# Two-layer transformer on eight cores: the first normalisation's modulation in two steps, unread products and smaller first loads

## The edit

Each call of `columns` ends with an increment of `made`; `finish_rest` is the gate arithmetic of `finish`. The first block now finishes only the shift and the scale of its normalisation (two VectorE operations); the other four vectors are copied by ScalarE at the block's end, and the gate arithmetic is done by VectorE at the start of the attention block. The two halves of the affine step are applied by ScalarE and VectorE, one each. The load of the exponential's table and the rounding of three constants to bf16 move to the attention block, the latter from ScalarE to GpSimd. TensorE gets unread products of 128x256: 23 ahead of the first transposes, 2 and 7 behind the two halves of the transposes back. The query and key weights are loaded in two pieces, those of groups 0 and 1 ahead of the constants, and no longer multiplied by the softmax scale, which the exponential applies. The lines that wait for loads move accordingly.

```diff
 class Modulation:
+    def multiply_in_two(self, pe):
+        pe.wait_ge(self.loaded, self.all_loaded)
+        pe.wait_ge(self.silu_ready, 1)
+        self.columns(pe, 0, 2)
+        self.columns(pe, 2, 6)
+
+    def finish_first(self, ve):
+        ve.wait_ge(self.made, 2)
+        ve.tensor_copy(self.mod[:, 0:1], self.psum[:, 0:1]).then_inc(self.first_ready, 1)
+        ve.tensor_scalar(self.mod[:, 1:2], self.psum[:, 1:2], 1.0, None, ALU.add).then_inc(self.first_ready, 1)
+
+    def keep_rest(self, act):
+        act.copy(self.mod[:, 2:6], self.psum[:, 2:6]).then_inc(self.step, 1)
+
+    def finish_rest(self, ve):
+        mod, sign, size, step = self.mod, self.sign, self.size, self.step
+        ve.wait_ge(step, 1)
...
 def add_layernorm
-                act.wait_ge(scales_ready, 1)
+                act.wait_ge(*scales_ready)
             if not by_vector:
-                for c in range(2):
-                    back_ready.wait(act, c + 1)
-                    act.activation(dst[:, tokens(c)], back[c][:, 0:CH], ACT.Identity, bias=add, scale=mul)
+                back_ready.wait(act, 1)
+                act.activation(dst[:, tokens(0)], back[0][:, 0:CH], ACT.Identity, bias=add, scale=mul)
+            last.get("scalar", lambda e: None)(act)
...
             between("vector", ve)
-            if by_vector:
-                for c in range(2):
+            if scales_ready is not None:
+                ve.wait_ge(*scales_ready)
+            for c in range(2):
+                if by_vector or c == 1:
                     back_ready.wait(ve, c + 1)
                     ve.tensor_scalar(dst[:, tokens(c)], back[c][:, 0:CH], mul, add, ALU.mult, ALU.add)
...
 def add_causal_attention
+                if g == 0 and s == 0:
+                    pe.wait_ge(*start["rounded"])
                 for bank in score_banks(s):
                     mm = pe.matmul(ps[:, bank, tile], k["ident_bf"], k["causal_bf"], start=False, stop=True, skip_group_check=True)
...
             def before():
-                pe.wait_ge(start["loaded"], start["loaded_count"])
+                pe.wait_ge(*start["qk"][0])
                 project_queries(0)
...
-                act.activation(pT[:, (g * HG + h) % NPT, kind * T:kind * T + w], exp_bank(n)[:, 0:w], ACT.Exp).then_inc(exp_ready, 1)
+                act.activation(pT[:, (g * HG + h) % NPT, kind * T:kind * T + w], exp_bank(n)[:, 0:w], ACT.Exp, scale=SCALE).then_inc(exp_ready, 1)
...
             def before():
+                load_table(act, k, ACT.Exp)
+                act.wait_ge(*start["const"])
                 for g in range(2):
                     round_queries(g)
...
             def before():
+                start["vector"](ve)
+                ve.wait_ge(*start["const"])
                 stack_queries(0)
...
             pool.memset(negmax[:], 0.0).then_inc(zeroed, 1)
+            start["gpsimd"](pool)
...
 def load_first
             sp.dma_start(wmod0[:], a["wmod0"]).then_inc(mod_loaded[0], 16)
+            wqk0 = a["wqk0"].rearrange("p (m g n) -> p m g n", m=2, g=NG)
+            sp.dma_start(wqk[0][:, :, 0:2, :], wqk0[:, :, 0:2, :]).then_inc(qk_loaded[0], 16)
             sp.dma_start(const[:, P:], a["const"][:, P:]).then_inc(const_loaded, 16)
-            sp.dma_start(wqk[0][:], a["wqk0"].rearrange("p (m g n) -> p m g n", m=2, g=NG)).then_inc(attn_loaded[0], 16)
+            sp.dma_start(wqk[0][:, :, 2:, :], wqk0[:, :, 2:, :]).then_inc(qk_loaded[1], 16)
...
-        def round_constants(act):
-            act.wait_ge(x_loaded, 32)
-            act.wait_ge(const_loaded, 16)
+        def round_constants(pool):
+            pool.wait_ge(x_loaded, 32)
+            pool.wait_ge(const_loaded, 16)
             for i, n in enumerate(("ident", "causal", "future")):
-                act.copy(const_bf[:, i, :], k[n])
+                pool.tensor_copy(const_bf[:, i, :], k[n]).then_inc(const_rounded, 1)
...
 def prepare_attention(pool)
-            pool.wait_ge(attn_loaded[0], 48)
-            pool.tensor_scalar(wqk[0][:, 0], wqk[0][:, 0], SCALE, None, ALU.mult)
...
 the first normalisation
+                    def begin_tensor(pe):
+                        pe.wait_ge(fixed_ready, 1)
...
-                                  scales_ready=mod0.ready, next_act=ACT.Exp,
-                                  first={"sync": lambda sp: load_first(sp, wmod0), "scalar": begin_scalar, "vector": prepare_constants, "gpsimd": prepare_attention},
-                                  middle={"tensor": mod0.multiply, "vector": mod0.finish, "scalar": round_constants})
+                                  scales_ready=(mod0.first_ready, 2),
+                                  first={"tensor": begin_tensor, "sync": lambda sp: load_first(sp, wmod0), "scalar": begin_scalar, "vector": prepare_constants, "gpsimd": prepare_attention},
+                                  middle={"tensor": mod0.multiply_in_two, "vector": mod0.finish_first}, last={"scalar": mod0.keep_rest},
+                                  idle_products=(23, 0, 2, 7))
```

More of the change, by code:

```diff
@@ L70, with __init__ @@
 class Modulation:
-    def __init__(self, nc, ctx, name, c, wmod, mod, loaded, psum, c_loaded=None):
+    def __init__(self, nc, ctx, name, c, wmod, mod, loaded, psum, c_loaded=None, kept=None):
         self.c_loaded, self.all_loaded = c_loaded or (loaded, 32), 16 if c_loaded else 32
@@ L78, in __init__ @@
         sb = lambda n, w: ctx.enter_context(nc.sbuf_tensor(f"{name}_{n}", [P, w], F32))
-        self.sil, self.sign, self.size = sb("silu", 1), sb("sign", 2), sb("size", 2)
+        self.sil = sb("silu", 1)
+        self.sign, self.size = kept or (sb("sign", 2), sb("size", 2))
         self.silu_ready, self.made, self.step, self.ready = (nc.alloc_semaphore(f"{name}_{n}") for n in ("silu_ready", "made", "step", "ready"))
+        self.first_ready = nc.alloc_semaphore(f"{name}_first_ready")
     def silu(self, act):
@@ L84, in silu, with columns @@
         act.activation(self.sil[:], self.c, ACT.Silu).then_inc(self.silu_ready, 1)
+    def columns(self, pe, lo, hi):
+        for j in range(lo, hi):
+            mm = pe.matmul(self.psum[:, j:j + 1], self.wmod[:, j * D:(j + 1) * D], self.sil[:], start=True, stop=True, skip_group_check=True)
+        mm.then_inc(self.made, 1)
     def multiply(self, pe):
@@ L88, in multiply @@
         pe.wait_ge(self.silu_ready, 1)
-        for j in range(6):
-            mm = pe.matmul(self.psum[:, j:j + 1], self.wmod[:, j * D:(j + 1) * D], self.sil[:], start=True, stop=True, skip_group_check=True)
-        mm.then_inc(self.made, 1)
+        self.columns(pe, 0, 6)
+    def multiply_in_two(self, pe):
[12 more added lines that the diff above has]
+        ve.wait_ge(step, 1)
+        gates = mod[:, 2::3]
+        ve.tensor_scalar(sign[:], gates, 0.0, 2.0, ALU.is_ge, ALU.mult).then_inc(step, 1)
+        ve.tensor_scalar(size[:], gates, -1.0, None, ALU.mult).then_inc(step, 1)
+        ve.tensor_scalar(mod[:, 4:5], mod[:, 4:5], 1.0, None, ALU.add).then_inc(step, 1)
+        ve.wait_ge(step, 4)
+        ve.scalar_tensor_tensor(out=size[:], in0=size[:], scalar=0.25, in1=gates, op0=ALU.max, op1=ALU.max).then_inc(step, 1)
+        ve.wait_ge(step, 5)
+        ve.scalar_tensor_tensor(out=gates, in0=sign[:], scalar=-1.0, in1=size[:], op0=ALU.add, op1=ALU.mult).then_inc(self.ready, 1)
     def finish(self, ve):
@@ L153, in __init__, with add_layernorm @@
         self.copy_joined, self.reverse, self.tokens, self.features, self.keep = copy_joined, reverse, tokens, features, keep
-def add_layernorm(nc, name, shared, banks, src, dst, ntok, mul, add, k, first={}, middle={}, tile_ready=None,
+def add_layernorm(nc, name, shared, banks, src, dst, ntok, mul, add, k, first={}, middle={}, last={}, tile_ready=None,
                   scales_ready=None, next_act=None, idle_products=(0, 0, 0, 0), by_vector=False, handover=None):
@@ L449, in project_queries @@
                 if g >= 2:
+                    pe.wait_ge(*start["qk"][1])
                     pe.wait_ge(qmax_ready, g - 1)
@@ L459, in project_values @@
             def project_values():
+                pe.wait_ge(*start["wv_wo"])
                 pe.wait_ge(k_stacked, 1)
@@ L695, in scale_weights @@
                 ve.wait_ge(rows_done, 1)
+                ve.wait_ge(*start["wv_wo"])
                 output.scale(ve, TURNED[:, 0:2 * P].rearrange("p (i c) -> p i c", c=P))
             def before():
+                start["vector"](ve)
+                ve.wait_ge(*start["const"])
                 stack_queries(0)
@@ L1756, in build_program @@
         mods = [sb(f"mod{i}", [P, 6]) for i in range(2)]
+        gates_kept = [sb(n, [P, 2]) for n in ("mod0_sign", "mod0_size")]
         cvec = [sb(f"c{i}", [P, 1]) for i in range(2)]
@@ L1788, in build_program @@
         attn_loaded, late_loaded = [sem("ld_attn0"), sem("ld_attn1")], sem("ld_late")
+        qk_loaded, const_rounded = [sem("ld_qk0"), sem("ld_qk0_rest")], sem("const_rounded")
```

(12 more changed lines are left out.)

## The program it belongs to

```python
mod = (_silu(L0_c) @ L0_wmod).reshape(L0_c.shape[0], 6, 1, -1)
sa, ca, ga, sb, cb, gb = (mod[:, 0], mod[:, 1], mod[:, 2], mod[:, 3], mod[:, 4], mod[:, 5])
ga = (2 * (ga >= 0) - 1) * jnp.maximum(jnp.abs(ga), 0.25)
gb = (2 * (gb >= 0) - 1) * jnp.maximum(jnp.abs(gb), 0.25)
h = _layernorm(x, axis=-1) * (1 + ca) + sa
x = x + ga * _L0_attn_ref(h, Wq, Wk, Wv, Wo)       # 16 heads of 8, causal softmax, scale 8 ** -0.25 on q and k
h = _layernorm(x, axis=-1) * (1 + cb) + sb
x = x + gb * _L0_ffn_ref(h, ...)                   # 8 experts, 2 chosen, and a shared one
...                                                # layer 1: the same form, relative attention, 64 experts
```

## The kernel as it stood

| | before |
|---|---|
| time, median of 3 runs | 294.27 us |
| lowest and highest of the 3 | 276.85 and 295.23 us |
| profiled execution: span of the slowest core | 274.3 us |
| profiled execution: spans of the 8 cores | 272.5 to 274.3 us |
| granted TensorE clock, every core | 1.000 |
| TensorE busy | 250.1 us (91%) |
| VectorE busy | 174.9 us (64%) |
| ScalarE busy | 145.2 us (53%) |
| GpSimd busy | 131.6 us (48%) |

### Its profile

How to read it: one execution, slowest core, us unless ns; L and a number is a source line. 1 busy time by engine, 2 the same in 40 slices (tenths; PEclk the granted TensorE clock), 3 DMA queues, 4 the chain that set the end, 5 groups by cost and what they waited for, 6 DMA issues and landing times. The chain is left out here.

```text
span 274.3 us, 4823 instructions; the slowest of 8 cores (272.5 to 274.3 us)
## 1 busy us (share of the span) xinstructions
PE 250.1 (91%) x1665; PEld 188.1 (69%) x1665; DVE 174.9 (64%) x421; ACT 145.2 (53%) x272; POOL 131.6 (48%) x192
## 2 busy tenths in 40 slices
PE   1698889889999899999978999999999999799996
PEld 1544655556557568878755677789989895599894
DVE  1529573685421689999985695878858562481663
ACT  4530353536483474445633856765647556469910
POOL 9632979678941039980062278547866500000000
PEclk9999999999999999999999999999999999999999
DMA  5484131402200042300010800000000000000000
GB/s 129 153 256 102 24 131 42 153 2 79 86 3 0 0 155 76 97 0 1 2 39 20 307 1 0 1 2 0 2 2 2 0 2 0 2 0 2 1 0 19
DMA packets 6055, 13.02 MB, mean 47 GB/s; under 512 B 1808, under 2 KB 3472, under 8 KB 5904
## 3 DMA queue, kind: packets, MB, share of 16 engines
q1 hardware_dynamic: 6032, 12.72, 15.2%
HBM read 12.59 MB, written 0.13 MB: 46 GB/s over the span
## 5 line engine op out<-in xcount | busy, mean ns | idle before, releaser
L614 ACT ACTIVATE cau_pT<-ps 128x512 f32<-128x512 f32 (+1 forms) x48 | 24.4, 528 | 29.7 <-PE ps L508 29.3
L672 DVE TENSOR_REDUCE cau_negmax<-ps 128x2 f32<-128x256 f32 (+3 forms) x32 | 25.6, 821 | 12.2 <-PE ps L484 12.1
L1186 DVE CUSTOM_DVE_ANT_0 ps<-ps,rel_diag 128x512 f32<-128x512 f32 x32 | 22.3, 700 | 15.4 <-PE ps L900 14.0
L1090 ACT ACTIVATE rel_probs<-ps,rel_negmax 128x512 f32<-128x512 f32 x32 | 21.9, 689 | 11.7 <-DVE rel_negmax L1186 11.1
L1095 ACT COPY rel_pT<-ps 128x512 f32<-128x512 f32 x31 | 18.1, 583 | 11.8 <-PE ps L981 11.8
L1480 PE MATMUL ps<-h_hi,up_hi 128*128 128x512 f32 (+1 forms) x68 | 24.0, 353 | 0.0
L1868 POOL TENSOR_TENSOR up_lo<-raw,up_hi 128x512 fp32r<-128x512 f32 (+1 forms) x18 | 23.1, 1283 | 1.4
L1481 PE MATMUL ps<-h_lo,up_hi 128*128 128x512 f32 (+1 forms) x68 | 23.0, 338 | 0.0
L1482 PE MATMUL ps<-h_hi,up_lo 128*128 128x512 f32 (+1 forms) x68 | 23.0, 338 | 0.0
L981 PE MATMUL ps<-const,rel_probs 128*128 128x128 f32 x128 | 19.2, 274 | 0.1
L67 PE MATMUL ps<-idle 128*128 128x256 bf16 x124 | 17.6, 273 | 1.6 <-DVE ln_modulated L342 1.2
(11 more groups left out here) (303 smaller groups left out, 676.1 us busy)
## 6 DMA issues: line engine op xcount, KB each, us to landing
raw<-in_up SPq DMA_DIRECT2D x8, 512.0 KB, 3.8
down<-in_down SPq DMA_DIRECT2D x1, 2176.0 KB, 9.8
wqk<-in_wqk SPq DMA_DIRECT2D x2, 512.0 KB, 5.7
raw<-in_down SPq DMA_DIRECT2D x2, 512.0 KB, 3.5
wmod<-in_wmod SPq DMA_DIRECT2D x2, 384.0 KB, 5.9
const_own<-in_own SPq DMA_DIRECT2D x1, 522.0 KB, 4.1
raw<-in_pe SPq DMA_DIRECT2D x1, 512.0 KB, 3.6
raw<-in_wp SPq DMA_DIRECT2D x1, 512.0 KB, 4.2
```

Of the source, the lines that this page charges most:

```text
L614: act.activation(pT[:, (g * HG + h) % NPT, kind * T:kind * T + w], exp_bank(n)[:, 0:w], ACT.Exp).then_inc(exp_ready, 1)
L672: ve.tensor_reduce(negmax[:, i, col:col + QW + 1:QW], ps[:, first:first + 2, 0:(i + 1) * P], AX_X, ALU.max, negate=True).then_inc(max_read ...
L1090: act.activation(probs[:, n % 2, i, :], S(i), ACT.Exp, bias=negmax[:, n, i:i + 1], scale=-1.0).then_inc(exp_ready, 1)
L1186: ve.tensor_tensor_reduce(S(i), S(i), diag_of(n, i), -1.0, -NEG, ALU.add, ALU.min, negmax[:, n, i:i + 1]).then_inc(max_ready, 1)
```

## Measured

Run time stayed within half a per cent, down by 0.48%.

| | before | after |
|---|---|---|
| median of 6 runs | 285.6 us | 275.48 us |
| lowest and highest | 276.55 and 307.37 us | 275.3 and 304.71 us |
| ratio of undisturbed runs | 1 | 0.9952, 95% interval 0.9937 to 0.9966 |
| profiled execution, slowest core | 274.3 us | 273.5 us |

In some executions of either kernel some of the cores, those of one die above all, run at a lower clock and the time is some 6 to 11% longer; the ratio leaves those out, so it and not the two medians tells what the change did: 0.48%, or 1.3 us of 276.8. The forecast was 3.4 us.

A forecast was written before the change was run, and what follows sets the result against it. The prediction took TensorE, slow after an idle start, to bound the path to the first score. Its terms summed to 3.8 us, counted as 3.4, from 276.85 to 273.4 us; range 271 to 292 us.

The forecast's parts named there:

- What bounds the kernel there: Before the first score product: the chain runs through TensorE, which runs slowly after an idle start, then recovers.
- Two short VectorE operations and the halved affine step: End of the modulation: 0.17 us operations replace 10.31 to 11.56, halves side by side take 0.51 for 1.02; some 1.2 us.
- The four projections, 6.4 to 4.3 us, 2.1 us less: Between first block and first score: four projections take 4.3 us in place of 6.4 if TensorE is up to speed.
- The stage ends near 11, 1.7 us earlier in all: First block: 23 unread products, if they speed TensorE, shorten the six modulation products until normalisation on VectorE takes over.
- The price of slow trailing products: First block's end: the 1.2 us gain is lessened by what products added between the transposes cost; no size given.
- The table's load ahead of the first rounding, 0.4 us taken off the sum: Start of attention: the exponential table's load now precedes the first rounding, so 3.4 us is counted, not 3.8.
- The exponential's scale, put at nothing: In the attention exponential: applying the softmax scale there costs nothing.
- Nothing later absorbs the shift: After the first score: the whole gain reaches the kernel's end, as the following loads move with their stage.
- The rival that was given: Before the scores: TensorE stays slow, unread products delay transposes, table load and rounding delay scores; 283 us, chance 0.02.
- The smaller loads, said to fit: Before the first score: the smaller weight loads fit under the four projections.

## Review

### Why the prediction was right in direction and too large in size

**The main cause of the measured outcome.** The change made the kernel 0.48% faster (ratio 0.9952, interval 0.9937 to 0.9966), some 1.3 us, because TensorE now runs the four projections mostly at full clock; it was not 3.4 us, because on seven of eight cores TensorE's granted clock fell back to half between 7.9 and 10.0 us, in or after the wait for the modulation weights, and the slowest core sets the time. With 12 more unread products in that wait, and nothing else changed, the clock stayed at 1.00 on all cores until after the first scores and the kernel took 272.8 us, ratio 0.986, some 3.9 us less than before. That the measured 275.48 us lies between the 271 and 292 us of the forecast says little for its sum: that range spans 21 us, six times the gain that was forecast.

**What bounds the kernel there: right.** The forecast said that the path to the first score runs through TensorE, at half pace after an idle start. With every unread product taken out the other parts of the change gave a ratio of 0.9992 (0.9974 to 1.001), no gain that can be measured.

**Two short VectorE operations and the halved affine step, some 1.2 us even on a slow TensorE: too large.** With every unread product taken out TensorE is slow all through the stage, and the first projection started only 0.46 us earlier than before (12.41 against 12.87, means of eight cores). From the start of the modulation products to it took 4.64 us in place of 5.20. The forecast had left out the transposes back, which TensorE does behind the modulation products: VectorE had the scale ready and then waited 0.81 us for them, on every core.

**The four projections, 6.4 to 4.3 us, 2.1 us less: right in the mean, in part by luck.** From the first projection to the first score took 5.91 us before and 3.84 after, means of eight cores. But four projections on a quick TensorE are shorter than was forecast, 3.61 us on core 0, and on the cores where the clock was low for the first of them they are longer: on core 5, the slowest, 5.94 became 4.65, 1.3 us less.

**"The stage ends near 11, 1.7 us earlier in all": this step failed.** The mean start of the first projection moved from 12.87 only to 12.77. Near 11 was right where the clock held: 11.34 on core 0, and 10.91 in the mean of all cores, 2.0 us earlier than before, once 12 more products filled the wait. On core 5 the clock fell in the stage: the modulation products took 2.18 us and not 1.50, the seven trailing products 1.70 and not 0.93, and these ended the stage at 13.40, 0.84 us behind the affine step. The forecast asked only whether the 23 products would bring TensorE up to speed. They did: the transposes right behind them took 0.66 us or 0.67 in place of 1.11 on seven cores, and 0.88 on core 1. It did not ask whether the speed would last over the wait, although the trace of the kernel before shows TensorE idle for 0.67 us until the weights landed, 0.51 to 1.12 over the cores. The price of slow trailing products was named for the products between the transposes alone; the seven behind them were not in the sum.

The Trainium skill, "TensorE: Matmul & The Clock Gate", section "HAM oscillation — how this bites in real kernels", tells of products that wait for a load again and again and find the clock low behind each wait. The trace agrees in kind: 1.39 us idle until the weights landed on core 5, then a granted clock of 0.50. The waits that the section tells of, about 3 to 5 us, are longer than those behind which the clock fell here, and the measurement decides: it also fell behind short ones.

**The table's load ahead of the first rounding, 0.4 us taken off the sum: not seen.** On core 0 ScalarE begins the rounding at 12.71, behind the load and 0.3 us after the first projection's end. The stacked keys are still ready at 14.80, before the fourth projection ends at 15.01, and the first score starts at 14.95. So where the clock held, the rounding delayed nothing. The exponential's scale, put at nothing, cost nothing: its operations take 597 ns in the median with it and without it.

**"Nothing later absorbs the shift": nearly right.** What a core had gained at its first score it still had, within some 0.5 us, at the last normalisation. The last expert stage lost about 0.4 us on every core: its products on `m_hidden` ended 3.7 us earlier on core 0 where they had begun 4.1 us earlier. TensorE waits 0.7 us for `m_hidden` there in place of 0.4. Why it does is open; no run tried it.

**Where the slowest core was left out.** The forecast summed one core's rows and took the sum for the kernel. The cores differ: the first score came 4.2 us earlier on core 0 and 0.1 us on core 7, 2.2 in the mean, while the latest core moved from 19.33 to 18.35, 1.0 us. The kernel's time follows the latest, and moved by 1.3. With the wait filled the latest first score was at 14.79, 4.5 us earlier, and the time fell by 3.9.

**The rival that was given: half of it happened.** "TensorE stays slow, unread products hold up transposes" came true for part of the stage, yet the kernel was not slower. With the trailing products removed the first projection started 1.6 us earlier and the projections took 2.0 us longer, 5.80 against 3.84; the time was 275.14 us, ratio 0.9941, against 0.9952. At half clock they cost at the end of the stage about what they give behind it.

**The smaller loads, said to fit: right.** The modulation products started at 8.07 in the mean in the profile of the changed kernel, 7.67 before, which looks like a price of the new order. As far as one execution of each kernel can tell it isn't: with the constants issued first again they started at 7.75, but with the new order and 12 more products, or with none, at 7.71 and 7.77. With the old order the ratio was 0.9958 (0.9931 to 0.9985), no better.

### What to carry to other kernels

Products that nobody reads buy TensorE's clock only for as long as TensorE stays busy: look at what it does from the last of them to the work that is to be quick, and fill the waits between too. Where a clock can fall at a moment that differs from core to core, read every core's granted clock and its first dependent product, since the slowest core is the time: a mean gain of 2.2 us was worth 1.3. And count filler at half clock where it stands at a block's end, 0.24 us a product here (1.70 for seven) against 0.13 (0.93).

### What the runs showed of the hardware

- The clock fell after short waits. On seven of eight cores TensorE was idle for 0.5 to 1.6 us and the granted clock went from 1.00 to 0.50: on one of them in the wait, on six once one-column products had begun behind it. With the wait filled, and the same one-column products behind it, it fell on none.
- A longer wait did not make the fall surer: core 0 waited 1.86 us and kept its clock, core 6 waited 0.50 us and lost it before 9 us. The moment is not set by the kernel alone. The Trainium skill, "TensorE: Matmul & The Clock Gate", section "Part 1: The HAM clock gate (the "warmup" mystery)", says that the monitor runs on its own time, which a kernel's start does not reset. The spread of the 23 first products over the cores, 4.24 to 5.09 us for the same work from the same start, agrees with it.
- A granted clock of 1.00 in the first microseconds doesn't mean 2.4 GHz: in the kernel before it reads 1.00 throughout, while the same projection takes 2.05 us at 12.91 and 1.08 at 33.20. The rise at the start is not in that record; only the durations show it.
